# Low halves and count additions of a graph stage placed on VectorE instead of GpSimd, and one-hot rows made ahead of the wait for x

## What was changed

GpSimd keeps the setup, the reciprocal standard deviations and the low halves of the first chunk of expert weights; these last now stand in its program behind the first four of the second layer norm's blocks, two after each. VectorE takes the low halves of the graph weights, of the hidden rows and of the router weights, and the nineteen additions of counts that GpSimd made. It also makes the one-hot rows of steps 0 to 3 ahead of its wait for x (before: steps 0 and 1), and step 4 after the statistics of two blocks.

```diff
--- before.py
+++ after.py
@@ -185,7 +185,6 @@
         dn_ready = sem("dn_ready")
         up_added = sem("up_added")
         dn_added = sem("dn_added")
-        first_dn_added = sem("first_dn_added")
         keys_ready = sem("keys_ready")
         packed_ready = sem("packed_ready")
         shift_ready = sem("shift_ready")
@@ -300,41 +299,12 @@
             pool.wait_ge(ve_ready, 1)
             pool.tensor_tensor(rstd[:], var_eps[:], minus_half[:], ALU.pow).then_inc(rstd_ready, 1)
 
-            for k in range(DK):
-                pool.wait_ge(wg_hi_ready, k + 1)
-                pool.tensor_tensor(wg_lo[:, k, :], wg_raw[:, k, :], wg_hi[:, k, :].bitcast(F32),
-                                   ALU.subtract).then_inc(wg_ready, 1)
-
             def weight_lo(*pieces):
                 for m in pieces:
                     pool.wait_ge(w_hi_ready, m + 1)
                     pool.tensor_tensor(w_lo[0][:, m, :], w_raw[0][:, m, :], w_hi[0][:, m, :].bitcast(F32),
                                        ALU.subtract).then_inc(w_ready, 1)
 
-
-            for b in range(NB):
-                pool.wait_ge(hg_hi_ready, b + 1)
-                pool.tensor_tensor(hg_lo[:, b, :], h[:, b % 2, :], hg_hi[:, b, :].bitcast(F32),
-                                   ALU.subtract).then_inc(hg_lo_ready, 1)
-                if b >= 1:
-                    weight_lo(2 * b - 2, 2 * b - 1)
-            pool.wait_ge(rt_hi_ready, 1)
-            pool.tensor_tensor(rwt_lo[:], rwt[:], rwt_hi[:].bitcast(F32), ALU.subtract).then_inc(rt_ready, 1)
-
-            for gr in (1, 2):
-                for jb in range(NB):
-                    pool.wait_ge(up_ready, NB * gr + jb + 1)
-                    if gr == 2:
-                        pool.wait_ge(up_added, jb + 1)
-                    pool.tensor_tensor(count[:, jb, 1, :], count[:, jb, 1, :], packed[:, jb, :],
-                                       ALU.add).then_inc(up_added, 1)
-                    if gr == 2 and jb == 0:
-                        continue
-                    if gr == 2:
-                        pool.wait_ge(dn_added, jb + 1)
-                    pool.wait_ge(dn_ready, NB * gr + jb + 1)
-                    pool.tensor_tensor(count[:, jb, 0, :], count[:, jb, 0, :], count_dn[:, jb, :],
-                                       ALU.add).then_inc(dn_added, 1)
 
             for b in range(NB):
                 pool.wait_ge(ve_ready, 2 + b)
@@ -344,6 +314,8 @@
                     pool.wait_ge(rstd_ready, 2 + b)
                     pool.tensor_tensor(shift[:, b:b + 1], neg_mean[:, b:b + 1], rstd[:, b:b + 1],
                                        ALU.mult).then_inc(shift_ready, 1)
+                if b < NB - 1:
+                    weight_lo(2 * b, 2 * b + 1)
 
         @block.scalar
         def _(act):
@@ -577,6 +549,26 @@
                                              accum_out=s[:, b:b + 1]).then_inc(dve_seq, 1)
                     dve.wait_ge(dve_seq, landed())
 
+            def graph_weight_lo(k):
+                dve.wait_ge(wg_hi_ready, k + 1)
+                dve.tensor_tensor(wg_lo[:, k, :], wg_raw[:, k, :], wg_hi[:, k, :].bitcast(F32),
+                                  ALU.subtract).then_inc(wg_ready, 1)
+
+            def graph_hidden_lo(b):
+                dve.wait_ge(hg_hi_ready, b + 1)
+                dve.tensor_tensor(hg_lo[:, b, :], h[:, b % 2, :], hg_hi[:, b, :].bitcast(F32),
+                                  ALU.subtract).then_inc(hg_lo_ready, 1)
+
+            def add_lower(gr, jb):
+                dve.wait_ge(dn_ready, NB * gr + jb + 1)
+                dve.tensor_tensor(count[:, jb, 0, :], count[:, jb, 0, :], count_dn[:, jb, :],
+                                  ALU.add).then_inc(dn_added, 1)
+
+            def add_upper(gr, jb):
+                dve.wait_ge(up_ready, NB * gr + jb + 1)
+                dve.tensor_tensor(count[:, jb, 1, :], count[:, jb, 1, :], packed[:, jb, :],
+                                  ALU.add).then_inc(up_added, 1)
+
             def exp_max(jb):
                 dve.wait_ge(ex_ready, 2 * jb + 2)
                 dve.tensor_tensor(ex_lin[:, jb, :], ex_lin[:, jb, :], ex_sl[:, jb % 2, :], ALU.max).then_inc(ex_max, 1)
@@ -597,12 +589,12 @@
             dve.tensor_scalar(dst_val_neg[:], dst_val[:], -1.0, None, ALU.mult).then_inc(keys_ready, 1)
             dve.wait_ge(iota_ready, 1)
 
-            one_hot_step(0)
+            for i in range(4):
+                one_hot_step(i)
+            dve.wait_ge(x_in, 32)
             for b in range(NB):
-                if b < 4:
-                    one_hot_step(1 + b)
-                if b == 0:
-                    dve.wait_ge(x_in, 32)
+                if b == 2:
+                    one_hot_step(4)
                 dve.bn_stats(stats[:, b, :], acc[:, b, :]).then_inc(dve_seq, 1)
                 landed()
             dve.wait_ge(dve_seq, seq[0])
@@ -616,7 +608,11 @@
             dve.scalar_tensor_tensor(shift[:], moments[:, :, 0], -1.0, rstd[:], ALU.mult, ALU.mult).then_inc(shift_ready, 1)
             one_hot_step(6)
             one_hot_step(7)
+            graph_weight_lo(0)
+            graph_weight_lo(1)
             one_hot_step(8)
+            graph_weight_lo(2)
+            graph_weight_lo(3)
             for b in range(3):
                 transposed_lo(b)
             unpack(0)
@@ -628,15 +624,21 @@
                 scores(b)
                 if b < NB - 1:
                     one_hot_step(10 + b)
+                    graph_hidden_lo(b)
             for b in range(NB):
                 dve.tensor_scalar(diag[:, b, :], ident[0:TB, 0:TB], s_dst[:, b:b + 1], None,
                                   ALU.mult).then_inc(diag_ready, 1)
             dve.tensor_scalar(s_src_b[:], s_src[:], ba_bc[:, 0:1], None, ALU.add).then_inc(dve_seq, 1)
             dve.wait_ge(dve_seq, landed())
             dve.tensor_scalar(s_src_s[:], s_src_b[:], SLOPE, None, ALU.mult).then_inc(scores_ready, 1)
+            graph_hidden_lo(NB - 1)
             one_hot_step(14)
             one_hot_step(15)
             unpack(1)
+            for jb in range(NB):
+                add_lower(1, jb)
+            for jb in range(NB):
+                add_upper(1, jb)
             one_hot_step(16)
             one_hot_step(17)
             exp_max(0)
@@ -648,10 +650,7 @@
             def weights(jb):
 
                 dve.wait_ge(up_added, NB + jb + 1)
-                if jb == 0:
-                    dve.wait_ge(first_dn_added, 1)
-                else:
-                    dve.wait_ge(dn_added, NB + jb)
+                dve.wait_ge(dn_added, NB + jb + 1)
                 w = ex_lin[:, jb, :].rearrange("p (f n) -> p f n", f=2)
                 dve.scalar_tensor_tensor(w, w, FLT_MAX, count[:, jb, :, 0:LO_N], ALU.min, ALU.mult).then_inc(attn_ready, 1)
 
@@ -663,8 +662,8 @@
             dve.wait_ge(dn_added, NB)
             lower_count(2, 0)
             upper_count(2, 0)
-            dve.tensor_tensor(count[:, 0, 0, :], count[:, 0, 0, :], count_dn[:, 0, :],
-                              ALU.add).then_inc(first_dn_added, 1)
+            add_lower(2, 0)
+            add_upper(2, 0)
             exp_max(4)
             for jb in range(NB):
                 if jb + 1 < NB:
@@ -675,11 +674,15 @@
                     weights_lo(jb - 1)
                 if jb + 1 < NB:
                     upper_count(2, jb + 1)
+                    add_lower(2, jb + 1)
+                    add_upper(2, jb + 1)
                 weights(jb)
             weights_lo(NB - 1)
 
             dve.wait_ge(ffn_vec_in, 48)
             dve.tensor_scalar(rb_neg[:], rb_col[:], -1.0, None, ALU.mult).then_inc(rb_ready, 1)
+            dve.wait_ge(rt_hi_ready, 1)
+            dve.tensor_tensor(rwt_lo[:], rwt[:], rwt_hi[:].bitcast(F32), ALU.subtract).then_inc(rt_ready, 1)
 
             def second_layernorm(b):
                 dve.wait_ge(agg_done, b + 1)
```

## The program it belongs to

```python
def _L0_gnn_ref(nodes, edge_index, W, b_w, a, b_a):
    h = nodes @ W + b_w
    s_dst = h @ a[:D_OUT]
    s_src = h @ a[D_OUT:]
    e = leaky_relu(s_dst[dst] + s_src[src] + b_a, negative_slope=0.2)
    w = exp(e)
    denom = segment_sum(w, dst, num_segments=625)
    return segment_sum((w / denom[dst])[:, None] * h[src], dst, num_segments=625)

# feed-forward: a tree of sigmoids gives leaf_probs over 8 experts
h = gelu(einsum('nd,edh->neh', x, w1) + b1)      # 512 -> 2048
y = einsum('neh,ehd->ned', h, w2) + b2           # 2048 -> 512
out = einsum('ned,ne->nd', y, leaf_probs)

x = x + gnn(layernorm(x), ...)
x = x + ffn(layernorm(x), ...)
```

## Where the time went without the edit

| | |
|---|---|
| median of 3 runs | 1033.33 us (1033.18 to 1036.64) |
| profiled execution: its time, its span | 1033.14 us, 1031.3 us |
| busy over the span: PE, DVE, ACT, POOL | 97%, 52%, 33%, 5% |
| POOL busy in all, all of it before 140 us | 48.9 us |
| busy us of 10 from 50, 60, 70, 80, 90, 100 us on: DVE | 9.82, 9.90, 9.86, 9.36, 10.00, 9.38 |
| the same: PE | 10.00, 7.30, 3.64, 9.21, 6.76, 9.28 |
| granted TensorE clock, share of full speed, the same | 1.00, 1.00, 0.62, 0.87, 0.83, 1.00 |
| PE, longest wait before 140 us: for DVE's `diag` (named `ex_sl`, L632) | 8.2 us |
| DVE low half of expert weights, 128x512, L776: mean of one | 685 ns |
| POOL low half of expert weights, 128x512, L311: mean of one | 1471 ns |
| POOL addition of counts, 125x314 int32, L329: mean of one | 1031 ns |

### One profiled run, no edit

How to read it: one execution, slowest core, us unless ns; L and a number is a source line. 1 busy time by engine, 2 the same in 40 slices (tenths; PEclk the granted TensorE clock), 3 DMA queues, 4 the chain that set the end, 5 groups by cost and what they waited for, 6 DMA issues and landing times.

```text
span 1031.3 us, 14811 instructions
## 1 busy us (share of the span) xinstructions
PE 1004.8 (97%) x5665; PEld 901.4 (87%) x5665; DVE 531.6 (52%) x1136; ACT 336.9 (33%) x631; POOL 48.9 (5%) x61
## 2 busy tenths in 40 slices
PE   8868999999999999999999999999999999999998
PEld 7757889889989898998998899889889988988996
DVE  7899853455344544445435533544454544454343
ACT  5435342233233233323322332333233333223321
POOL 2163400000000000000000000000000000000000
PEclk9998999999999999999999999999999999999999
DMA  3300055222221111222222222221112222222001
GB/s 94 115 1 1 1 154 172 82 83 82 82 82 61 63 50 71 81 81 81 81 81 81 81 81 81 81 73 55 51 66 81 81 81 81 81 81 81 0 0 50
DMA packets 37371, 74.03 MB, mean 72 GB/s; under 512 B 2188, under 2 KB 2316, under 8 KB 37221
## 3 DMA queue, kind: packets, MB, share of 16 engines
q1 hardware_dynamic: 37346, 73.70, 20.9%
HBM read 72.41 MB, written 1.28 MB: 71 GB/s over the span
## 4 chain that ended last, share of the span: by engine, by line
PE 89%; DVE 7%; issue 1%; DMA 1%; SPq 0%; POOL 0%; POOLq 0%; ACT 0%; DVEq 0%
PE y_ps L796 14%; PE r_ps L795 14%; PE y_ps L794 14%; PE r_ps L794 14%; PE y_ps L795 14%; PE r_ps L796 14%; DVE oh_src L542 2%; DVE oh_dst L546 2%; DMA acc<-in_x 1%; PE y_ps L808 1%; DVE ex_sl L575 1%; PE y_ps L891 0%; DMA ba_bc<-in_b_a 0%; PE r_ps L899 0%; DVE ex_sl L632 0%
## 5 line engine op out<-in xcount | busy, mean ns | idle before, releaser
L491 ACT ACTIVATE g<-r_ps,b_now 128x314 f32<-128x314 f32 (+1 forms) x256 | 133.7, 523 | 601.5 <-PE r_ps L796 601.5
L795 PE MATMUL r_ps<-xt_lo,w_hi 128*128 128x314 f32 (+1 forms) x1024 | 316.1, 309 | 0.0
L755 DVE CAST h_hi<-g 128x314 fp32r<-128x314 f32 (+1 forms) x256 | 83.0, 324 | 452.2 <-ACT g L491 452.2
L794 PE MATMUL r_ps<-xt_hi,w_hi 128*128 128x314 f32 (+1 forms) x1024 | 314.5, 307 | 0.0
L796 PE MATMUL r_ps<-xt_hi,w_lo 128*128 128x314 f32 (+1 forms) x1024 | 312.7, 305 | 0.0
L796 PE MATMUL y_ps<-w_hi,h_lo 128*125 128x512 f32 x640 | 252.6, 395 | 0.0
L794 PE MATMUL y_ps<-w_hi,h_hi 128*125 128x512 f32 x640 | 251.8, 393 | 0.0
L795 PE MATMUL y_ps<-w_lo,h_hi 128*125 128x512 f32 x640 | 250.7, 392 | 0.0
L795 PEld LDWEIGHTS r_ps<-xt_lo,w_hi 128*128 128x128 f32 x1024 | 193.4, 189 | 5.3
L794 PEld LDWEIGHTS r_ps<-xt_hi,w_hi 128*128 128x128 f32 x1024 | 193.2, 189 | 5.4
L796 PEld LDWEIGHTS r_ps<-xt_hi,w_lo 128*128 128x128 f32 x1024 | 193.3, 189 | 0.0
(11 more groups left out here) (113 smaller groups left out, 356.5 us busy)
## 6 DMA issues: line engine op xcount, KB each, us to landing
w_raw<-in_w SPq DMA_DIRECT2D x64, 1024.0 KB, 6.9
b_bc<-in_b SPq DMA_DIRECT2D x1, 1920.0 KB
acc<-in_x SPq DMA_DIRECT2D x1, 1200.0 KB
out_x<-acc SPq DMA_DIRECT2D x5, 240.0 KB
w_raw<-in_w_gnn SPq DMA_DIRECT2D x1, 1024.0 KB, 12.1
xn<-in_a_vec SPq DMA_DIRECT2D x2, 240.0 KB
xn<-in_b_w SPq DMA_DIRECT2D x1, 240.0 KB
b_bc<-in_b SPq DMA_DIRECT2D x1, 80.0 KB
```

What stands on the lines that cost most here:

```text
L491: act.activation(g[:, j % 2, n0:n0 + nw], r_ps[:, u % 3, 0:nw], ACT.Gelu, bias=b1_now[:, j:j + 1]).then_inc(gelu_done, 1)
L755: dve.tensor_copy(h_hi[:, j % 2, cols], g[:, j % 2, cols]).then_inc(h_hi_ready, 1)
L794: pe.matmul(out_ap, lhs[0], rhs[0], start=start, stop=False)
L795: pe.matmul(out_ap, lhs[0], rhs[1], start=False, stop=False)
```

## Forecast, written ahead of the run

VectorE was taken to set the pace of the first 120 us, with TensorE waiting for it. -16 us up to the end of the counts, -1 in attention and +4 in the second layer norm gave -13, so 1020.5 us, range 1014 to 1027.

## Measured

Change in run time: -1.5%.

The changed kernel takes 1019.25 us (median of 4 runs, 1018.30 to 1019.88) against 1034.61 us for the kernel before (median of 4, 1033.18 to 1036.64). The ratio is 0.9849 with a 95% interval of 0.9827 to 0.9871: 1.5% faster. The forecast was 1020.5 us with a range of 1014 to 1027. The profiled execution has a span of 1018.0 us, 13.3 us under the 1031.3 us of the kernel before.

A forecast was written before the change was run, and what follows sets the result against it.

The forecast's parts named there:

- The wait of 3.9 us for x: VectorE's wait for x early in the graph stage: fills with one-hot steps 2 and 3, saving 3.9 us.
- Graph weights: VectorE during the graph weights: 4 us of stalls beside GpSimd go; VectorE's own subtractions take 0.6 to 0.7 us each.
- Scores and diagonals: VectorE from 50 to 78 us: 14 us of stalls go; a new wait on the first hidden row costs 1 us.
- The expert weights' low halves leave the scores: Expert-weight subtractions on GpSimd no longer stall VectorE among the scores; counted inside the 14 us from 50 to 78 us.
- The additions: Group 1: 5 us of VectorE stalls go, ten additions cost 4 us; the last nine additions replace stalls of the same size.
- The second step: Attention blocks, after the end of the counts: 1 us more saved.
- Second layer norm: GpSimd's low halves between deviations make the fifth some 3 us late; TensorE waits: 4 us lost, with stalls of VectorE.
- the case in which the eight low halves stall the statistics: Second layer norm: all 11 us of low halves land on TensorE's path; TensorE's pace and a lower clock leave 1032 us.
- The sum: Whole kernel: -16 us to the end of the counts, -1 attention, +4 second layer norm, -13 us, so 1020.5 us.

## Review

### Why the prediction was right, and where two of its steps missed

**The main cause.** About 10 of the 15 us came from ending stalls of VectorE (what it saved, less the work that it took over), and about 4 us from filling its wait for x. VectorE is nearly full over most of the first 105 to 120 us of this kernel, and it stood still for about 1.0 us for each of GpSimd's 1.3 us subtractions that fell on one-hot rows, score products or diagonals. The run that shows it added eight subtractions on GpSimd whose results nobody waits for, at places where VectorE makes one-hot rows and diagonals: 1027.42 us against 1019.25 us, 8.2 us for eight. The change put 29 more instructions on VectorE and still lowered its busy time from 531.6 to 517.5 us. The Trainium skill says in "Trainium Architecture — The Big Picture", section "What this means for kernel authors", of the port pair that VectorE and GpSimd share that "it's an exclusive lock (not a bandwidth split)"; the rows agree, since VectorE's rows lengthen by most of a whole subtraction (0.36 to 1.32 us) rather than by a share.

**Point by point.**

- *The wait of 3.9 us for x would fill with one-hot steps 2 and 3, for 3.9 us.* Right. The new order of one-hot rows alone, on the kernel before, took 1030.18 us against 1034.35 us, 4.2 us (3.5 us by the ratio).
- *Graph weights: 4 us of stalls go, 2.5 us of subtractions come.* Right, within what one trace can tell: up to the first scores the kernel gained 5.90 us (44.48 to 38.58), of which 3.95 us are the wait for x. The remaining 1.95 us are 0.9 to 1.6 us in three other kernels with the same instructions up to there. The stalls themselves are in the trace before: four rows beside GpSimd's four subtractions are 4.0 us longer in all than undisturbed ones.
- *Scores and diagonals: 14 us of stalls go, five subtractions and a new wait of 1 us come, 10 us net.* Right: the rows that GpSimd lengthened there are 13.8 us longer in all than undisturbed ones, and the stage gained 9.71 us, with the new wait at 1.0 us (VectorE for ScalarE's first high half, which waits for the expert weights' transfer). With all nine subtractions of graph weights and hidden rows back on GpSimd the kernel took 1023.09 us, 3.8 us more (5.2 us by the ratios to the kernel before beside each).
- *The expert weights' low halves leave the scores.* The forecast had this inside the 14 us of stalls. It is the most valuable single part: putting these eight subtractions back among the scores cost 5.4 us (1024.62 us), 8.2 us of stalls less the 2.8 us that their late place costs.
- *The additions.* The forecast had 1 us from group 1 (5 us of stalls less 4 us of additions) and 1 us more from the attention blocks. The first held: with all additions on GpSimd again this stage took 15.45 us instead of 14.24 us, 1.2 us. The stage gained 2.36 us from before to after. Of the other 1.2 us, 0.5 us are two waits in the kernel before, for ScalarE's copies of the counts; the rest is not resolved:

```profile
83.77 0.33 DVE L553 TENSOR_SCALAR count_dn<-packed 125x314 int32<-125x314 int32 x1 [0.28 <-ACT packed L390]
84.31 0.32 DVE L553 TENSOR_SCALAR count_dn<-packed 125x314 int32<-125x314 int32 x1 [0.22 <-ACT packed L390]
```

The second step, 1 us more from the attention blocks, missed in its sign: the attention stage became 1.34 us longer than before, and with the additions on GpSimd again it was 1.20 us shorter than in the changed kernel. GpSimd's additions of group 2 had partly stalled VectorE at moments when it would have waited for ScalarE's high halves anyway (those waits are 3.3 us after, 1.6 us before); on VectorE each pair of additions stands ahead of the next attention weights, for which TensorE now waits four times, 1.5 us in all. With all additions on GpSimd the whole kernel took 1019.81 us against 1019.25 us: in the sum this part of the change is worth next to nothing.
- *Second layer norm: 4 us come back, from late deviations and from stalls of VectorE.* The step was over-sized. The late place costs 2.8 us (1027.42 us with the subtractions made among the scores and again late, less 1024.62 us with them made among the scores only), and 2.19 us by the traces of before and after. The forecast had the fifth deviation 3 us late, reckoning with one every 1.9 us before; only the first three came so, the others 2.5 and 4.6 us apart, and the fifth came 10.78 us behind the first. It now comes 12.97 us behind it. The stalls did not come, and so neither did the case in which the eight low halves stall the statistics and the gain is lost. Rows of VectorE in the changed kernel, at times when GpSimd subtracts (107.66 to 110.20 and 110.92 to 113.44 us), in the timeline:

```profile
107.51 0.69 DVE L495 BATCH_NORM_STATS2 stats<-acc 125x6 f32<-125x512 f32 x1
...
108.59 0.74 DVE L689 SCALAR_TENSOR_TENSOR acc<-y_ps,rden,acc 125x512 f32<-125x512 f32 x1
109.37 0.69 DVE L495 BATCH_NORM_STATS2 stats<-acc 125x6 f32<-125x512 f32 x1
...
112.95 0.67 DVE L503 TENSOR_TENSOR xt_lo<-r_ps,xt_hi 128x500 fp32r<-128x500 f32 x1
```

The same three forms in the kernel before, at times when GpSimd is idle:

```profile
132.35 0.75 DVE L686 SCALAR_TENSOR_TENSOR acc<-y_ps,rden,acc 125x512 f32<-125x512 f32 x1
133.13 0.70 DVE L523 BATCH_NORM_STATS2 stats<-acc 125x6 f32<-125x512 f32 x1
...
136.79 0.68 DVE L531 TENSOR_TENSOR xt_lo<-r_ps,xt_hi 128x500 fp32r<-128x500 f32 x1 [1.36 <-ACT xt_hi L358]
```

The lengths are the same. A statistic reads one fp32 tensor from SBUF, and the other two read one of their tensors from PSUM. What stalled elsewhere were one-hot rows in 16 bits, the unpacking of counts and the diagonals (one tensor and a scalar), and products or subtractions of two SBUF tensors. The Trainium skill names this border in "GPSIMD Engine Reference", section "Key points": contention is with instructions "in a 2-port perf mode or with two SBUF inputs". The traces agree for the two SBUF inputs (a score product of 1.80 instead of 0.69 us) and for the rows with one SBUF input that kept their length. That the one-hot rows and diagonals run in such a mode is not shown here; the one-hot rows are at least fast ones, 626 columns in 0.38 us where a statistic of 512 takes 0.69 us.

**What TensorE waits for instead.** In the second layer norm the changed kernel has a new limit; its waits of TensorE, 0 to 140 us (us in total, times, longest):

```profile
PE y_ps L811 <- DVE oh_src L514: 4.4, 1, 4.4
PE r_ps L805 <- ACT xn L323: 2.4, 3, 1.2
...
PE r_ps L902 <- DVE ex_lin L655: 1.5, 4, 0.8
PE r_ps L879 <- DVE ex_sl L629: 0.9, 1, 0.9
```

The wait for the diagonals, 8.2 us at its longest before, is 0.9 us; the wait for one-hot step 16, which stands behind the ten additions of group 1, is about as long as before (4.4 us, 4.0 us before); and the 2.4 us for the normalised blocks come from GpSimd's queue.

**The sum.** Forecast 13 us (from 1033.33 us that is 1020.3 us; 1020.5 us was put down). Measured were 14.4 us by the traces at the last transposition, 13.3 us at the end of the two profiled executions, and 15.4 us by the timed medians. That the number came out so well is in part luck: the layer norm cost 1.8 us less and group 1 gained 1.4 us more than forecast, and the attention stage went the other way by 2.3 us. Put back alone, the parts cost 5.4 us (place of the expert weights' low halves), 3.8 us (graph weights and hidden rows) and 0.6 us (additions), and the order of rows alone gained 4.2 us: 14.0 us of 15.4 us. By the ratios to the kernel before beside each run they are 6.2, 5.2, 1.0 and 3.5 us, 15.9 us of 15.6 us. So they account for the change within what the runs can tell.

### What to carry to other kernels

Work on GpSimd is not free because GpSimd is idle: price each two-tensor operation there by what VectorE does meanwhile, and where VectorE paces the stage and is in 16-bit rows, tensor-scalar operations or two-SBUF operations, do the operation on VectorE if that takes less than the stall: here 0.68 us instead of 1.0 us for a subtraction, but 0.40 instead of 0.5 us for an addition, which in the sum gained nothing. What has to stay on GpSimd belongs beside VectorE work that reads PSUM or takes statistics, and behind, not between, the small operations that others wait for. The sign to look for in a trace is one instruction form with two lengths, and the length of a GpSimd operation between them.

### What the runs showed of the hardware that was not expected

- While GpSimd subtracts 128x512 fp32, VectorE got through about one operation of the stalling kind for each subtraction, and the stall ended with the GpSimd work; eight subtractions cost 8.2 us.
- Batch norm statistics (0.69 us) and operations with one PSUM tensor (0.67 and 0.74 us) ran beside the same subtractions at full pace, and GpSimd's subtractions took 2.51 to 2.54 us a pair beside them. Beside score products, one-hot rows and diagonals in the kernel before a pair took 2.60 to 3.07 us, so there the hindrance went both ways.
- The transfer of the second chunk of expert weights differs between executions whatever the kernel: in the profiled execution of the changed kernel ScalarE waited 7.2 us for it, and in the kernel with all additions on GpSimd, whose code is the same from there on, 5.3 us. Where it came late TensorE waited 0.5 us for it, and the rest of the span was 897.0 us (1018.0 less 121.05) instead of 895.9 us (1017.9 less 121.98). With only the new order of rows, on the kernel before, it was 7.5 us and 897.35 us; in the kernel before 5.4 us and 895.8 us. This is why the changed kernel's gain is 14.4 us at the last transposition and 13.3 us at the end of the profiled execution, and it is not part of the change.
